# Pacing of the row scatters and GpSimd drains in a fused cross-attention and mixture-of-experts kernel

## The edit

The wait before each scatter names another dense step: three scatters per step from step 16 on become two per step from step 14 on. A GpSimd drain (the engine waits until its own earlier instructions are complete) stands behind the wait for all scatters, and one behind each of the first 16 of the 39 scatter-adds (`NT` is 16, `ET` is 39). No data, buffer or DMA is changed.

```diff
                     for t in range(NT):
-                        pool.wait_ge(s["gu_done"], (NT * slot + t) // 3 + 16)
+                        pool.wait_ge(s["gu_done"], (NT * slot + t) // 2 + 14)
                         pool.indirect_dma_start(xbuf[:, :],
                                                 bass.IndirectOffsetOnAxis(ap=pos[:, slot, t:t + 1], axis=0),
                                                 xn[:, t, :].bitcast(U32), None).then_inc(s["scattered"], 16)
                 pool.wait_ge(s["scattered"], 16 * 2 * NT)
+                pool.drain()
                 pool.wait_ge(s["x_out"], 16 * NGT)
                 for t in range(ET):
                     pool.wait_ge(s["ysb_done"], t + 1)
                     after(pool, "y_out", 16 * t)
                     pool.indirect_dma_start(out[:, :], ..., compute_op=ALU.add).then_inc(s["y_out"], 16)
+                    if t < NT:
+                        pool.drain()
                 pool.wait_ge(s["y_out"], 16 * ET)
```

## The computation

```python
def moe_forward(hidden_states, router_w, w1, w2, w_gate, w_up, w_down):
    x = hidden_states.reshape(-1, h)              # 2048 tokens of 256
    top_logits, top_indices = jax.lax.top_k(x @ router_w, TOPK)     # 2 of 8
    scores = jax.nn.softmax(top_logits, axis=-1)
    sorted_pos = jnp.argsort(top_indices.reshape(-1), stable=True)
    permuted = x[sorted_pos // TOPK]              # rows grouped by expert
    for e in range(E):
        g, u = jnp.split(permuted * mask @ w1[e], 2, axis=-1)
        out = out + jnp.where(mask, silu(g) * u @ w2[e], 0.0)
    unperm = jnp.zeros_like(out).at[sorted_pos].set(out)
    combined = (unperm.reshape(T, TOPK, h) * scores[..., None]).sum(axis=1)
    shared = jax.nn.silu(x @ w_gate) * (x @ w_up) @ w_down
    return combined + shared
x = x + _L0_ffn_ref(_layernorm(x), ...)
```

## Baseline

| | |
|---|---|
| time, median of 3 runs | 997.44 us (997.11 to 997.52) |
| the profiled execution | 1001.56 us, span of its profile 999.8 us |
| TensorE (PE) busy | 946.5 us, 95% of the span |
| VectorE (DVE) busy | 796.8 us, 80% |
| ScalarE (ACT) busy | 735.8 us, 74% |
| GpSimd (POOL) busy | 454.6 us, 45% |
| mean granted TensorE clock | 0.989 |

### Profiler output for the unedited kernel

One profiled execution on the slowest core, in us unless ns is written; L12 is line 12 of the kernel. 1 busy time (PEld: TensorE's weight loads), 2 busy tenths in 40 slices (PEclk: granted clock), 3 DMA queues, 4 the chain that ended last, 5 costly groups with the idle time before them and its releaser, 6 DMA issues.

```text
span 999.8 us, 21699 instructions
## 1 busy us (share of the span) xinstructions
PE 946.5 (95%) x7240; PEld 674.9 (67%) x7240; DVE 796.8 (80%) x1707; ACT 735.8 (74%) x1370; POOL 454.6 (45%) x673
## 2 busy tenths in 40 slices
PE   5699999999999999999999999999999999999991
PEld 2476777777777777777777777766556666666661
DVE  6889999999899999999999999976997644444440
ACT  6988889888888888888888888854556455555550
POOL 5244665555555555455455464511066223333332
PEclk9999999999999999999999999999999999999996
DMA  9934201010010010010001001314367523333221
GB/s 219 289 105 82 64 2 54 25 47 27 23 49 27 23 48 26 25 40 31 28 29 43 28 27 44 104 55 152 108 201 238 196 38 69 55 49 59 35 31 21
DMA packets 37162, 70.35 MB, mean 70 GB/s; under 512 B 4032, under 2 KB 25152, under 8 KB 36928
## 3 DMA queue, kind: packets, MB, share of 16 engines
q1 hardware_dynamic: 27600, 54.39, 17.0%
q0 software_dynamic: 9456, 14.59, 8.6%
HBM read 55.52 MB, written 18.68 MB: 74 GB/s over the span
## 4 chain that ended last, share of the span: by engine, by line
PE 78%; DVE 7%; DMA 5%; ACT 4%; issue 3%; POOL 2%; SPq 0%; POOLq 0%; DVEq 0%; ACTq 0%
PE b_pj L344 23%; PE b_sc L370 10%; PE b_tr L360 8%; PE b_o L399 7%; PE b_acc L442 5%; PE b_pj L1315 4%; DMA out<-xn 4%; PE b_o L1337 4%; PE b_pt L389 3%; PE b_pj L1382 2%; PE b_tr L1315 2%; PE b_o L1427 2%; PE b_sc L1315 2%; PE b_pt L1326 1%; PE b_tr L1382 1%
## 5 line engine op out<-in xcount | busy, mean ns | idle before, releaser
L696 POOL TENSOR_TENSOR root<-vareps,neghalf 128x4 f32<-128x4 f32 (+1 forms) x128 | 174.1, 1360 | 10.0
L689 POOL TENSOR_TENSOR var<-ssq,unit 128x4 f32<-128x4 f32 (+1 forms) x128 | 54.3, 424 | 254.8 <-DVE ssq L522 254.8
L344 PE MATMUL b_pj<-w_hi,xq 128*128 128x512 f16 x384 | 147.9, 385 | 1.1 <-DVE xq L678 0.8
L344 PE MATMUL b_pj<-w_lo,xq 128*128 128x512 f16 x384 | 147.5, 384 | 0.0
L454 ACT ACTIVATE sq<-b_pj 128x512 f32<-128x512 f32 x192 | 114.7, 597 | 38.3 <-PE b_pj L344 35.2
L522 DVE TENSOR_REDUCE ssq<-sq 128x4 f32<-128x512 f32 x192 | 130.2, 678 | 9.3 <-ACT sq L454 9.3
L533 DVE TENSOR_TENSOR nrm<-raw,rstd 128x512 f32<-128x512 f32 x192 | 128.3, 669 | 1.5 <-POOL rstd L700 1.2
L1291 POOL DMA_INDIRECT out<-xn x39 | 61.7, 1583 | 146.5 <-DMA out<-xn 96.2
L370 PEld LDWEIGHTS b_sc<-kT,qT 128*128 128x128 f32 x1024 | 121.7, 192 | 6.0 <-ACT qT L481 1.7
L370 PE MATMUL b_sc<-kT,qT 128*128 128x64 f32 x1024 | 122.5, 273 | 0.7 <-ACT qT L481 0.7
L360 PE MATMUL b_tr<-ident,nrm 128*128 128x128 f32 x768 | 116.4, 274 | 6.8 <-DVE nrm L533 3.6
(11 more groups left out here) (314 smaller groups left out, 2259.1 us busy)
## 6 DMA issues: line engine op xcount, KB each, us to landing
nst<-in_ffw SPq DMA_DIRECT2D x40, 512.0 KB, 3.7
wload<-in_ffw SPq DMA_DIRECT2D x20, 512.0 KB, 4.4
xbuf<-zero SPq DMA_DIRECT2D x39, 129.0 KB, 2.8
xn<-xbuf SPq DMA_DIRECT2D x9, 516.0 KB, 4.8
x_sb<-in_x SPq DMA_DIRECT2D x4, 512.0 KB, 14.1
wproj<-in_ctxT SPq DMA_DIRECT2D x1, 2048.0 KB, 10.1
xhl<-in_w_all SPq DMA_DIRECT2D x4, 512.0 KB, 18.0
wproj<-in_wprojT POOLq DMA_DIRECT2D x4, 512.0 KB, 6.4
```

Source lines behind the costliest of these rows:

```text
L344: last = pe.matmul(o, x, w[kind][:, k, at:at + BANK], start=(k == 0 and n_ == 0), stop=(k == KT - 1 and n_ == len(terms) - 1))
L696: pool.tensor_tensor(root[:, r % 2, c, :], vareps[:, r % 2, c, :], neghalf[:, 0:1].unsqueeze(2).to_broadcast(shape), ALU.pow).then_inc(s[" ...
```

## Expected

The prediction took the serial scatter-adds of the last stage to set the end. Scatters 0 us plus drains 0 us left the time unchanged at 997.5 us, range 994.0 to 1000.6, with chance 0.51 of the same.

## Measured

About level: a run takes 0.49% less time than it did.

With the change the kernel takes 995.16 us (median of 15 runs, 991.61 to 999.98). In the same comparison the kernel before takes 1000.71 us (15 runs, 997.11 to 1004.93). The ratio is 0.9951, 95% interval 0.9933 to 0.9969: faster by 0.5%, about 5 us (the quotient of the two medians would be 0.9945; the ratios in this document are not that quotient). The profiled execution took 995.24 us with a span of 993.5 us.

The account below looks back on a forecast made before the run.

Parts of the forecast that it names:

- 0 us from the scatters: Last dense steps: last scatter issued 1.4 us later, absorbed by slack before TensorE's first gather, so 0 us on the path.
- 0 us from the drains: Drain behind the scatters and 16 in the scatter-add loop: all lie where GpSimd would wait anyway, adding 0 us.
- The drain behind the scatters costs nothing: Behind the wait for all scatters: this drain runs while GpSimd would wait anyway, 0 us.
- A drain shorter than the landing wait adds nothing to a round: Scatter-add loop: 16 drains lie in landing waits of 3.2 us each; a shorter drain adds 0 us.
- The prediction's way to the slower side: Scatter-add loop: drains make GpSimd notice landings later, 0.2 us in 16 rounds, 3.2 us, 1000.6 us; slower had chance 0.23.
- The new pace of the scatters stays off the path: Last dense steps: last scatter issued near 782.3 instead of 780.95, +1.4 us, but 0 us on the path.
- the loads back: Loads after the last scatter: move with it from 785.55 to about 787.0 us.
- the 1.8 us of the forecast: Slack between the first group loaded at about 791.8 us and TensorE's first gather at 793.63.
- The scatter-adds are a serial chain that sets the end: Last stage: each scatter-add waits for the one before to land; time added between landing and next issue counts in full.
- the prediction's own way to a gain: Scatter-add rounds: shifted transfers could move a few landings longer by about 1 us; faster had chance 0.26.

## Looking back

### Why the prediction was wrong

The forecast was no change, 997.5 us, with the drains adding nothing and removing nothing. The kernel became faster by 0.5% (ratio 0.9951, interval 0.9933 to 0.9969).

**The main cause.** At the end of the program GpSimd runs a drain of its own, and the whole kernel waits for it. In the six profiles its length goes with the number of DMAs that GpSimd has issued since it last drained: 6.85 us for 87, 3.23 us for 39, 1.93 us for 23. In the kernel before it takes 6.85 us, from 992.7 us on, when the last DMA has already landed. With the change it takes 1.93 us, because the drains ahead of it have dealt with most of that work, largely in places where GpSimd waits anyway. 6.85 - 1.93 = 4.92 us come off the end; the drains in the loop give back up to 1.4 us (below), which leaves at least 3.5 us. The measured ratio is a gain of 4.9 us, 3.1 to 6.7 us by its interval, so the two agree, but the runs do not resolve the 1.4 us. With the one drain behind the scatters alone 3.62 us come off the end, and the kernel was faster by 4.5 us (2.8 to 6.2). The lengths in the profiles, by the DMAs issued since the last drain:

| drains in the program | DMAs left for the last drain | last drain, us | ratio to before |
|---|---|---|---|
| none, old pace (before) | 87 | 6.85 | 1 |
| none, new pace | 87 | 6.85 | 0.9999 |
| one, behind the scatters | 39 | 3.23 | 0.9955 |
| one, behind the sixteenth scatter-add | 23 | 1.93 | 1.0003 |
| 17, old pace | 23 | 1.93 | 0.9954 |
| 17, new pace (the change) | 23 | 1.93 | 0.9951 |

87 is 16 plain DMAs from GpSimd's queue, 32 scatters and 39 scatter-adds. The three lengths lie on a line of about 0.08 us for each DMA ((3.23 - 1.93) / 16 = 0.081, (6.85 - 3.23) / 48 = 0.075). Without the 16 plain ones they would not (0.081 and 0.113), so these seem to count too. The drain behind the scatters says the same: 3.99 us is 0.083 us for each of 16 + 32 DMAs, and 0.125 for each of the 32 alone. The number of DMAs fits better than their packets: each of the 32 scatters has 48 packets in the trace and each scatter-add 144, at nearly the same price. Neither was isolated by a run. What the drain does with each finished DMA no run shows.

**The step that failed.** The forecast added up 0 us from the scatters and 0 us from the drains, and left everything else as it was. It asked only what a drain adds where it stands, and not what it takes off a later one. The sum stopped at the issue of the last scatter-add, 988.70 us, and took the rest as fixed. The span was 999.8 us: 11.1 us lay behind that issue, where a scatter-add lands in 3.8 us. The 7.3 us that are left had no busy engine and no DMA in them (every engine 0.00 us, DMA share 0.00, from 992.5 to 999.7 us), and the prediction did not ask what they were. The line of the block's end named it: one GpSimd drain of 6851 ns. No busy time counts a drain, and the chain of waits is followed back from the last busy instruction: where that stands 11 us ahead of the end of the span, it is not the whole chain.

**The drain behind the scatters costs nothing.** This was right. With the change it runs 3.99 us from 789.4 us on, and the first scatter-add starts at 812.2.

**A drain shorter than the landing wait adds nothing to a round.** The forecast held the 16 drains in the loop against waits for a landing of 3.2 us. This was right only by half, and it asked for the wrong length. A drain behind a scatter-add is not short: the 16 take 4.09 us in the median, from just ahead of the issue until about the landing, though each has only one new DMA to deal with. They start 0.22 us ahead of the issue and end 0.07 us behind the landing, in the median of the 16, and not with the end of the issue's 1.55 us; with the drains alone it is the same. So each of them lasted as long as its DMA was in flight. With a drain 0.84 us pass from a landing to the next issue, without one 0.75 us, in the median of every profile; over 16 rounds that is 1.4 us. The prediction's way to the slower side had this mechanism at 0.2 us a round. It is real, at about half the size, and about cancels what the 16 drains in the loop take off the last one beyond the first drain: 3.23 - 1.93 = 1.3 us. So the one drain behind the scatters is enough for the gain that was measured.

**The new pace of the scatters stays off the path.** This was right: the last scatter was forecast 1.4 us later and came 1.38 us later against the dense steps, and the first gather did not move. The size of one term was off: the loads back were forecast to move by as much, and moved 0.27 us, because they start 3.5 us after the issue of the last scatter, for which they wait, and not 4.6 us as before. So more slack was left than the 1.8 us of the forecast. The pace alone measured 0.9999 (0.9982 to 1.0016).

**The scatter-adds are a serial chain that sets the end.** This was right, before and after: the last output is ready at 980.29 and 983.91 us, the last scatter-add issued at 988.70 and 987.47 us. The chain was 4.8 us shorter in the profile after, which looks like most of the difference of the two spans and is not its cause: with the new pace alone it was as short (175.3 us) at no gain in the median, and with the drains alone it was 179.2 us at the full gain. So the prediction's own way to a gain, landings that move, is not what made the kernel faster.

The chain sets the end by little. ScalarE hands over a tile every 4.61 us, and a round in which nothing is in the way takes about 4.5, so the adds catch up with ScalarE. The third tile from the end, ScalarE's output and its scatter-add, before and then after:

```profile
973.60 0.46 ACT L1500 ACTIVATE xn<-b_o,uys 128x256 f32<-128x256 f32 x1
979.66 1.55 POOL L1291 DMA_INDIRECT out<-xn  x1 [2.88 <-DMA out<-xn]
```

```profile
977.22 0.46 ACT L1503 ACTIVATE xn<-b_o,uys 128x256 f32<-128x256 f32 x1
978.45 1.55 POOL L1292 DMA_INDIRECT out<-xn  x1 [2.97 <-DMA out<-xn]
```

The add starts 5.6 us behind its tile before and 0.8 us behind it after. With the one drain behind the scatters alone it was 0.3 us, and the chain 174.5 us, the shortest of all six profiles. By estimate from these numbers that is close to the least that this stage allows, and time added to a round counts in full only as long as the adds lag behind their tiles. No run tested that.

### What to carry to other kernels

In this kernel the last 7 us were a drain that no busy time shows. Ask what lies between the last landing and the end of the span, above all where GpSimd has issued many DMAs: its drain at the end of the block grew by about 0.08 us for each, and here a drain of 3.99 us, in 23 us in which GpSimd had no other work (788.9 to 812.0 us), took 3.62 us off the end. One drain in one long idle stretch was as good as 17 within what the runs resolve (0.9955 and 0.9954, each to 0.0018). One in a tight loop with 64 DMAs behind it left no gain (1.0003). A split of two spans into stages needs a run that repeats only one of them, as a stage can differ between two profiles by as much as the whole effect (the chain: 180.1 us before, 175.3 us with the new pace alone, at a ratio of 0.9999).

### What the runs showed of the hardware

**Every long round of a scatter-add has a fetch of instructions in it.** Most rounds of the scatter-add chain take about 4.55 us, but between one and five of the 38 in each profile take 5.2 us or more. The DMA records of one such round of the kernel before, from 941.9 to 947.2 us, of which the first strips show the share of the DMA engines in 40 slices:

```profile
DMA  0000000000000006395889975211000000000000
...
q0 software_dynamic: 144, 0.13, 21.8%
q8 instruction: 1, 0.02, 1.7%
```

The round before it, 937.2 to 941.8 us, for comparison:

```profile
DMA  0000000000000000000097899999510000000000
...
q0 software_dynamic: 144, 0.13, 23.3%
```

The page names queue 8 `instruction`, and its packets are called fetches of instructions here. Each of the 62 of the kernel before is 16 KB and takes 1.0 us in the median, the one in this round 1.5 us; a packet of the scatter-add takes 0.1 us in the median of the round. The strip of the round without a fetch stops sharply, the one with it has a long tail. All 20 long rounds of the six profiles (the one with the drain of 64 DMAs apart) have such a fetch between issue and next issue, while only 13 of the 38 rounds in a profile have one at all. Their excess adds up to 6.0 us in the profile before, 4.4 us with the drains alone and 1.4 us after, which is most of what the chains differ by. How a fetch would lengthen a round is not shown, and no run took the fetches away: that the two go together is read from the records and not shown by an experiment.

**The last drain is exact.** 6851 ns with and without the new pace and 1930 to 1932 ns in three kernels, while the whole time of one kernel spreads by up to 8.6 us between executions. A repeatable piece like this can be read from one profile.
